# Attention, projection, FFN and two layer norms on one core: projection and FFN share buffers, and the last sum of squares gets another PSUM bank

## The edit

`mix` loses its own buffers for the attention output, the head spreading and the inverse sums; they lie in buffers that `feed` uses later (`first`, `up_room`, `up_hi`, `up_lo`). The up weights are loaded in `mix`'s chunk 1, copied by ScalarE in its last chunk and subtracted by VectorE before the last tile of that chunk. When the last chunk of attention output has been cut, x1's first chunk is read into the same buffer. In `feed`, t_hi and t_lo lie in the buffers of the output weights, and the loads and the split of the up weights are gone. GpSimd issues the scatter of `mix`'s chunk 6 behind the last sum of chunk 7. In `feed` the last sum of squares goes to `ps_u[:, 0, 0, :]`, without the wait for the scaling of the chunk before.

```diff
-    def pe_squares(self, pe, n):
-        pe.wait_ge(self.scaled, n * (NPIECE + 1) + 1)
+    def pe_squares(self, pe, n, bank=None):
+        if bank is None:
+            bank = self.psum[:, 1, :]
+            pe.wait_ge(self.scaled, n * (NPIECE + 1) + 1)
         for tile in range(KT):
             pe.wait_ge(self.squared, n * NPIECE + tile // PIECE + 1)
-            ins = pe.matmul(self.psum[:, 1, :], self.ones, self.squares[:, tile, :], ...)
+            ins = pe.matmul(bank, self.ones, self.squares[:, tile, :], ...)
...
-    def act_root(self, act, n):
+    def act_root(self, act, n, bank=None):
+        bank = self.psum[:, 1, :] if bank is None else bank
...
 def mix(...):
-        att = sb("att", [P, KT, CH], F32)
-        inv = sb("inv", [3 * H, 2, CH], F32R)
-        heads_of = sb("heads_of", [3 * H, KT, P], F32R)
-        heads_in = sb("heads_in", [3 * H, KT, P], F32)
-        parts = sb("parts3", [P, 3, CH], F32R)
+        up_flat = [w[:, :, :].rearrange("p k m -> p (k m)") for w in (up_room, up_hi, up_lo)]
+        heads_in = up_flat[0][0:3 * H, 0:KT * P]...
+        heads_of = up_flat[1][0:3 * H, 0:KT * P]...
+        inv = up_flat[1][0:3 * H, KT * P:KT * P + 2 * CH]...
+        parts = up_flat[2][:, 0:3 * CH]...
+        sums = up_flat[0][:, KT * P:KT * P + CH]
...
 # sync, chunk(c)
                 if more:
                     load_x(c + 1)
+                if c == 1:
+                    sp.wait_ge(inverses_out, DMA)
+                    sp.dma_start(up_room[:, :, :], up).then_inc(up_loaded, DMA)
+                if not more:
+                    sp.wait_ge(a_split, NCH * KT)
+                    sp.dma_start(att[:, :, :], x1[0].rearrange("(k p) t -> p k t", p=P)).then_inc(next_in, DMA)
             chunks(sp, chunk, ZS, 1, 1)
+            sp.wait_ge(next_in, DMA)
...
 # scalar, chunk(c), behind act_root(c - 1)
+                if not more:
+                    act.wait_ge(up_loaded, DMA)
+                    act.wait_ge(inv_spread, NCH * KT)
+                    act.activation(up_hi[:, :, :], up_room[:, :, :], ACT.Copy).then_inc(up_hi_done, 1)
...
 # gpsimd, chunk(c)
                 norm.pool_z(pool, c, z[:, slot, :, :], range(1, 5))
-                if past:
+                if past and more:
                     scatter(c - 1, behind)
                 norm.pool_z(pool, c, z[:, slot, :, :], range(5, KT - 1))
             chunks(pool, chunk, ZS, 1, 1)
             norm.pool_z(pool, NCH - 1, z[:, (NCH - 1) % ZS, :, :], [KT - 1])
-            scatter(NCH - 1, (NCH - 1) % ZS)
+            for n in (NCH - 2, NCH - 1):
+                scatter(n, n % ZS)
...
 # vector, end of chunk(c)
+                else:
+                    dve.wait_ge(up_hi_done, 1)
+                    dve.tensor_tensor(up_lo[:, :, :], up_room[:, :, :], up_hi[:, :, :].bitcast(F32), ALU.subtract).then_inc(up_split, 1)
...
 def feed(...):
-        x = sb("x4", [P, XS, KT, CH], F32)
-        t_hi = sb("t_hi", [P, 2, KT, CH], F32R)
-        t_lo = sb("t_lo", [P, 2, KT, CH], F32R)
-        up_hi = sb("up_hi", [P, KT, FM], F32R)
-        up_lo = sb("up_lo", [P, KT, FM], F32R)
+        x_later = sb("x4", [P, XS - 1, KT, CH], F32)
+        t_hi, t_lo = (w[:, :, :]... for w in (w_hi, w_lo))
...
+        def x_of(c):
+            return x_later[:, c % XS - 1, :, :] if c % XS else first[:, :, :]
...
-            sp.dma_start(up_in[:, :, :], up).then_inc(up_loaded, DMA)
-            load(0)
             sp.dma_start(w_dn[:, :, :, :], down).then_inc(down_in, DMA)
             sp.dma_start(rows[:, 0, :], perm).then_inc(index_in, DMA)
             for c in range(1, NCH):
...
-            act.wait_ge(up_loaded, DMA)
-            act.activation(up_hi[:, :, :], up_in[:, :, :], ACT.Copy).then_inc(up_hi_done, 1)
...
-            norm.act_root(act, NCH - 1)
+            norm.act_root(act, NCH - 1, ps_u[:, 0, 0, :])
...
-            dve.wait_ge(up_hi_done, 1)
-            dve.tensor_tensor(up_lo[:, :, :], up_in[:, :, :], up_hi[:, :, :].bitcast(F32), ALU.subtract).then_inc(up_split, 1)
...
-            pe.wait_ge(up_split, 1)
...
-            norm.pe_squares(pe, NCH - 1)
+            norm.pe_squares(pe, NCH - 1, ps_u[:, 0, 0, :])
```

More of the change, by code:

```diff
@@ L935, in pe @@
         ins.then_inc(self.summed, 1)
-    def pe_squares(self, pe, n):
-        pe.wait_ge(self.scaled, n * (NPIECE + 1) + 1)
+    def pe_squares(self, pe, n, bank=None):
+        if bank is None:
+            bank = self.psum[:, 1, :]
+            pe.wait_ge(self.scaled, n * (NPIECE + 1) + 1)
         for tile in range(KT):
             pe.wait_ge(self.squared, n * NPIECE + tile // PIECE + 1)
-            ins = pe.matmul(self.psum[:, 1, :], self.ones, self.squares[:, tile, :], start=(tile == 0), stop=(tile == KT - 1))
+            ins = pe.matmul(bank, self.ones, self.squares[:, tile, :], start=(tile == 0), stop=(tile == KT - 1))
         ins.then_inc(self.summed, 1)
@@ L957, in act_square @@
         act.activation(self.piece(self.squares, i), self.piece(z, i), ACT.Square).then_inc(self.squared, 1)
-    def act_root(self, act, n):
+    def act_root(self, act, n, bank=None):
+        bank = self.psum[:, 1, :] if bank is None else bank
         act.wait_ge(self.summed, n * 2 + 4)
         act.wait_ge(self.scaled, n * (NPIECE + 1) + 1)
-        act.activation(self.root[:, :], self.psum[:, 1, :], ACT.Sqrt, bias=self.eps[:, :], scale=1.0 / D).then_inc(self.rooted, 1)
+        act.activation(self.root[:, :], bank, ACT.Sqrt, bias=self.eps[:, :], scale=1.0 / D).then_inc(self.rooted, 1)
     def dve_invert(self, dve, n):
@@ L992, with mix @@
 ZS = 3
-def mix(nc, x_chunks, att_o, att_l, inv_parts, spread, w_hi, w_lo, bias_o, places, x1):
+def mix(nc, x_chunks, att_o, att_l, inv_parts, spread, w_hi, w_lo, bias_o, places, x1, up, att, up_room, up_hi, up_lo):
     with ExitStack() as ctx:
@@ L1004, in sem @@
             return ctx.enter_context(nc.semaphore(name))
-        att = sb("att", [P, KT, CH], F32)
-        inv = sb("inv", [3 * H, 2, CH], F32R)
-        heads_of = sb("heads_of", [3 * H, KT, P], F32R)
-        heads_in = sb("heads_in", [3 * H, KT, P], F32)
-        parts = sb("parts3", [P, 3, CH], F32R)
+        up_flat = [w[:, :, :].rearrange("p k m -> p (k m)") for w in (up_room, up_hi, up_lo)]
+        heads_in = up_flat[0][0:3 * H, 0:KT * P].rearrange("p (k q) -> p k q", k=KT)
+        heads_of = up_flat[1][0:3 * H, 0:KT * P].rearrange("p (k q) -> p k q", k=KT)
+        inv = up_flat[1][0:3 * H, KT * P:KT * P + 2 * CH].rearrange("p (s t) -> p s t", s=2)
+        parts = up_flat[2][:, 0:3 * CH].rearrange("p (a t) -> p a t", a=3)
+        sums = up_flat[0][:, KT * P:KT * P + CH]
         a_hi = sb("a_hi", [P, KT, CH], F32R)
@@ L1042, in mix @@
         x1_rows = x1.rearrange("c d t -> (c d) t")
+        up_loaded = sem("up_loaded")
+        up_hi_done = sem("up_hi_done")
+        up_split = sem("up_split")
+        next_in = sem("next_in")
         norm = Norm(nc, ctx, ones[:, :], 1, tile_used, 4, 1)
-        sums = sb("sums3", [P, CH], F32)[:, :]
         block = ctx.enter_context(nc.Block())
@@ L1250, in _, with feed @@
             norm.pe_squares(pe, NCH - 1)
-def feed(nc, x1, perm, up, down, out):
+def feed(nc, x1, perm, first, w_hi, w_lo, up_hi, up_lo, down, out):
     with ExitStack() as ctx:
@@ L1265, in feed @@
         XS = 4
-        x = sb("x4", [P, XS, KT, CH], F32)
-        t_hi = sb("t_hi", [P, 2, KT, CH], F32R)
-        t_lo = sb("t_lo", [P, 2, KT, CH], F32R)
-        up_hi = sb("up_hi", [P, KT, FM], F32R)
-        up_lo = sb("up_lo", [P, KT, FM], F32R)
+        x_later = sb("x4", [P, XS - 1, KT, CH], F32)
+        t_hi, t_lo = (w[:, :, :].rearrange("p k d -> p (k d)").rearrange("p (s k t) -> p s k t", s=2, k=KT) for w in (w_hi, w_lo))
         w_dn = sb("w_dn", [P, FH, MT, FD], F32)
@@ L1279, in feed @@
         index_in = sem("index_in4")
-        up_loaded = sem("up_loaded")
         down_in = sem("down_in")
-        up_hi_done = sem("up_hi_done")
-        up_split = sem("up_split")
         x_loaded = [sem(f"x_loaded4_{i}") for i in range(XS)]
@@ L1294, in feed @@
         norm = Norm(nc, ctx, ones[:, :], 2, z_added, 2, PIECE)
-        up_in = norm.squares[:, 0:KT // 2, :].rearrange("p a c -> p (a c)").rearrange("p (k m) -> p k m", k=KT)
+        def x_of(c):
+            return x_later[:, c % XS - 1, :, :] if c % XS else first[:, :, :]
         block = ctx.enter_context(nc.Block())
@@ L1304, in load @@
                 for i in range(NPIECE):
-                    sp.dma_start(norm.piece(x[:, c % XS, :, :], i),
+                    sp.dma_start(norm.piece(x_of(c), i),
                                  x1[c, i * PIECE * P:(i + 1) * PIECE * P, :].rearrange("(k p) t -> p k t", p=P)).then_inc(x_loaded[c % XS], DMA)
-            sp.dma_start(up_in[:, :, :], up).then_inc(up_loaded, DMA)
-            load(0)
             sp.dma_start(w_dn[:, :, :, :], down).then_inc(down_in, DMA)
@@ L1318, in _ @@
         def _(act):
-            act.wait_ge(up_loaded, DMA)
```

(40 more changed lines are left out.)

## What the kernel has to compute

```python
# x: (2, 2048, 1024) f32, 32 query heads, 8 key/value heads of 32
qkv = x @ w_qkv.T + b_qkv                      # rope on q and k
attn = softmax(causal(q @ k.T / sqrt(32)))     # f32
x = layernorm(x + (attn @ v) @ w_o.T + b_o)    # "projection", gives x1
t = x[:, perm].reshape(4096, 16, 64)           # 16 blocks of 64
t = gelu(einsum('bhd,hdm->bhm', t, up))        # up: (16, 64, 256)
t = einsum('bhm,hmd->bhd', t, down)            # down: (16, 256, 64)
x = layernorm(x + t[:, unperm])                # "FFN"
```

## The kernel as it stood

| | |
|---|---|
| time, median of 3 runs | 3381.06 us (3379.17 to 3383.29) |
| profiled execution | 3372.86 us |
| its span | 3371.1 us, mean granted TensorE clock 0.977 |
| busy: TensorE (PE), VectorE (DVE), ScalarE (ACT), GpSimd (POOL) | 3226.2, 2319.1, 1601.8, 2085.2 us |
| TensorE idle before the FFN's first matmul | 34.29 us |
| x1's first chunk, last piece: issue to landing | 8.17 us |
| copy and subtraction of the up weights in the FFN | 1.91 and 2.29 us |

### Its profile

How to read it: one execution, slowest core, us unless ns; L and a number is a source line. 1 busy time by engine, 2 the same in 40 slices (tenths; PEclk the granted TensorE clock), 3 DMA queues, 4 the chain that set the end, 5 groups by cost and what they waited for, 6 DMA issues and landing times. The chain is left out here.

```text
span 3371.1 us, 51150 instructions
## 1 busy us (share of the span) xinstructions
PE 3226.2 (96%) x18554; PEld 1941.7 (58%) x18554; DVE 2319.1 (69%) x4766; ACT 1601.8 (48%) x3017; POOL 2085.2 (62%) x1455
## 2 busy tenths in 40 slices
PE   8999997999999999999999999999998899995996
PEld 7888885555555555555555555555553688862442
DVE  4323223988888888888888888888885466653885
ACT  3111110565566565566566566566566121214873
POOL 2444443577776776776776776776777255642775
PEclk9999997999999999999999999999999899997998
DMA  5443444010110110120110210210202433414231
GB/s 176 147 126 122 125 119 127 27 52 27 52 52 27 52 52 27 52 52 27 54 50 27 57 47 27 61 44 25 61 21 70 154 123 133 154 50 150 101 125 75
DMA packets 158635, 256.65 MB, mean 76 GB/s; under 512 B 46672, under 2 KB 55120, under 8 KB 156592
## 3 DMA queue, kind: packets, MB, share of 16 engines
q1 hardware_dynamic: 147888, 219.81, 21.2%
q0 software_dynamic: 10496, 33.57, 2.6%
HBM read 153.71 MB, written 98.57 MB: 75 GB/s over the span
## 5 line engine op out<-in xcount | busy, mean ns | idle before, releaser
L663 ACT ACTIVATE probs<-ps_s 128x512 f32<-128x512 f32 (+3 forms) x2560 | 1196.6, 542 | 841.6 <-PE ps_s L827 678.1
L713 POOL TENSOR_TENSOR pairs<-probs 128x1024 f32<-128x1024 f32 (+2 forms) x640 | 1231.6, 1945 | 436.2 <-ACT probs L663 388.1
L741 DVE TENSOR_REDUCE part_max<-ps_m 128x1 f32<-128x512 f32 x1536 | 1000.0, 684 | 81.8 <-PE ps_m L817 81.7
L827 PE MATMUL ps_s<-q_st,k_st 98*128 98x512 f32 (+3 forms) x2560 | 988.2, 399 | 10.7 <-ACT probs L663 6.8
L817 PE MATMUL ps_m<-k_st,q_st 96*128 96x512 f32 (+3 forms) x2560 | 905.7, 377 | 23.9 <-DMA q_st<-qk_halves 20.6
L827 PEld LDWEIGHTS ps_s<-q_st,k_st 98*128 98x128 f32 x2560 | 484.0, 190 | 559.2 <-ACT probs L663 258.4
L838 PE MATMUL ps_o<-probs,v_st 128*32 128x512 f32 (+3 forms) x5120 | 602.4, 542 | 1.9 <-POOL probs L697 1.9
L737 DVE CUSTOM_DVE_ANT_0 ps_m<-ps_m,causal 128x128 f32<-128x128 f32 (+3 forms) x1024 | 496.0, 498 | 126.2 <-PE ps_m L817 123.5
L817 PEld LDWEIGHTS ps_m<-k_st,q_st 96*128 96x128 f32 x2560 | 490.3, 193 | 111.9 <-issue 20.8
L847 PE MATMUL ps_m<-pairs,ones 128*32 128x512 f32 (+1 forms) x2560 | 306.5, 551 | 1.0 <-POOL pairs L713 1.0
L291 DVE SCALAR_TENSOR_TENSOR prod<-ps_qk,bqk,trig 128x512 f32<-128x512 f32 x160 | 109.0, 743 | 264.5 <-PE ps_qk L323 144.4
(11 more groups left out here) (96 smaller groups left out, 3469.9 us busy)
## 6 DMA issues: line engine op xcount, KB each, us to landing
qk_halves<-halves SPq DMA_DIRECT2D x160, 256.0 KB
q_st<-qk_halves SPq DMA_DIRECT2D x64, 512.0 KB, 4.7
q_st<-qk_halves SPq DMA_DIRECT2D x64, 256.0 KB, 3.4
att_o<-o_sb SPq DMA_DIRECT2D x64, 256.0 KB, 2.4
z<-x_chunks SPq DMA_DIRECT2D x8, 2048.0 KB, 13.5
x<-x SPq DMA_DIRECT2D x32, 512.0 KB, 7.1
x_in<-x_chunks SPq DMA_DIRECT2D x7, 2048.0 KB, 11.8
att<-att_o SPq DMA_DIRECT2D x7, 2048.0 KB, 8.6
```

Of the source, the lines that this page charges most:

```text
L663: act.activation(probs[:, x % RING, j, off:CH], ps_s[:, n % SB, off:CH], ACT.Exp, scale=HD ** -0.5).then_inc(exp_done, 1)
L713: pool.tensor_tensor(pairs[:, x // 2 % 2, heads, off:CH], probs[:, (x - 1) % RING, heads, off:CH], probs[:, x % RING, heads, off:CH], ALU. ...
L741: dve.tensor_reduce(part_max[:, j, t, g:g + 1], ps_m[:, bank, 0:w], AX.X, ALU.max).then_inc(m_used, 1)
L827: pe.matmul(ps_s[:, n % SB, off:CH], k_st[0:ROWS + 2, p % 2, kt * P:(kt + 1) * P], q_st[0:ROWS + 2, c, j, off:CH], start=True, stop=True). ...
```

## Measured

New time over old: 0.9952, so close to no change.

The changed kernel took 3365.32 us, the median of 5 runs (3359.72 to 3370.85), against 3381.06 us before, now also the median of 5 (3377.04 to 3386.4). The ratio is 0.9952 with a 95% interval of 0.9938 to 0.9965, that is 11.8 to 21.0 us less. The prediction was 3366.7 us. In the later series of the experiments one execution of the kernel before, of fourteen, took 4397.61 us at a mean granted clock of 0.663, and the ratios leave it out.

What follows compares the result with a forecast made beforehand. TensorE was taken to set the pace inside both stages, the change acting where it stands still: the seam and the last chunk's normalisation. Terms 10.3 + 1.0 + 3.0 = 14.3 us less gave 3366.7 us, range 3363 to 3371.

Steps and rivals of the forecast that it cites:

- The early reads: Seam between projection and FFN: with reads and weight splits done in the projection, TensorE starts at about 3058.0, 10.3 us less.
- The step behind it: FFN start: t_hi can start at 3055.5, and TensorE at about 3055.5 + 1.06 + 1.24 + 0.2 = 3058.0.
- no engine was late with its first instruction: Seam, part of the strongest way to miss: the other engines start their code late, for 2 us more.
- The down weights landed 4.8 us behind their issue: FFN start: first in the queue, taken to land like the up weights, 4.8 us after 3055.5, at 3060.3.
- they would only just be in time: FFN start: down weights needed after the first up pair (2.93 us), at 3060.9, against 3060.3; this barely fits.
- The splits in the projection cost nothing: Last projection chunk: ScalarE is free for 27 us and VectorE waits several us per tile for TensorE, so no cost.
- The scatter's new place: Last projection chunk: moving chunk 6's scatter frees GpSimd, whose three sums end at 3018.5 instead of 3019.45, 1.0 us less.
- The last sum of squares: FFN's last chunk: in the free bank it starts at about 3336.5, ends at 3346.6 rather than 3349.64, 3.0 us less.
- The sum: Whole kernel: 10.3 + 1.0 + 3.0 = 14.3 us less, so 3366.7 us; faster by over 0.2% at 0.95.

## Afterwards

### Why the prediction was right, and where its sizes were off

The main cause of the 15.7 us (3381.06 to 3365.32 us, ratio 0.9952, 0.9938 to 0.9965) is that the FFN's first matmul no longer waits for anything that is read behind the barrier: the up weights and x1's first chunk are read, and the weights split, during the projection. TensorE starts 2.4 us behind the FFN's first instruction, where it had waited 12.8 us. With these early reads and splits alone the kernel was 9.8 us faster (5.4 to 13.9 us by the interval of the ratio; the medians are 3374.61 us and 3382.23 us).

**The early reads, forecast 10.3 us: right.** The chains measure 10.4 us. The step behind it, that the start then waits only for the split of x1's first piece, its high part t_hi (1.06 us) and its low part t_lo (1.24 us), held; no engine was late with its first instruction. The gain is not a sum of two gains. With x1's first chunk put back behind the barrier TensorE started at 10.9 us, with the up weights put back there at 10.45 us: either one alone recovers only 1.9 or 2.3 us, since the other branch is nearly as long (8.5 us until the chunk has landed, or 4.9 us for the weights, 1.9 for the copy and 2.3 for the subtraction). The down weights landed 4.8 us behind their issue, as forecast. That they would only just be in time was a misreading: it took them to be needed one pair of up products (2.93 us) behind the first matmul, but the first down product starts 5.7 us behind it (5.8 us in the kernel before), 8.1 us behind the FFN's first instruction, so some 3 us were to spare.

**The splits in the projection cost nothing: right for the change as made, not by itself.** VectorE and ScalarE had the idle time that the prediction counted, but VectorE's subtraction held up GpSimd. In the changed kernel a sum on GpSimd took 3.27 us beside it, in a stretch with room for it; with the up weights put back behind the barrier, and so no subtraction there, the same sum took 1.28 us. With the scatter left in its old place the same subtraction stretched a scatter instruction from 0.96 to 2.86 us and put the sum of z 5.0 us behind the last addition instead of 3.1; with the subtraction moved to where GpSimd is idle it was 3.15 us again. So the scatter's new place also protects the early split. The Trainium skill, "SBUF — State Buffer", section "Who interferes with whom", says that a VectorE instruction with two inputs in SBUF contends with a GpSimd instruction that reads SBUF. The 3.27 us agree. The section also infers that descriptor generation is spared by such an instruction. Here the instruction of an indirect transfer took 2.86 us beside it, so the instruction as a whole was not spared; whether its descriptors or its reading of the row numbers waited, no run separates.

**The scatter's new place, forecast 1.0 us: right in its mechanism, too small.** In the projection's last chunk the scatter of the chunk before no longer stands ahead of GpSimd's last sums, on which TensorE's sum of z (the values before the norm) waits. That sum starts 1.0 us sooner behind VectorE's last addition, 2.14 us instead of 3.14. What the term left out is TensorE's clock during the sum of z and the sum of squares behind it. With a pause of 2.2 us before it the sum ran at a granted clock of 1.00 (2.4 GHz) and took 1.13 us; behind the old pause of 3.2 us it ran at 0.55, most of it at the 1.2 GHz level, and took 1.93 us. All four profiles with the new order have 1.12 to 1.13 us there, all four with the old one 1.93 to 2.08 us. The squares' sum that follows starts at 1.2 GHz either way and took 9.29 to 9.42 us against 9.18 to 10.09, partly by chance. Between the last addition (the row of VectorE that adds the last tile) and the root (ScalarE's, of the squares' sum), with the new order alone, 15.11 us were measured instead of 17.69: 2.6 us, and 1.9 to 2.6 us over the profiles. The Trainium skill, "TensorE: Matmul & The Clock Gate", section "What's actually happening", says that the throttled state is the default and that activity releases it; the granted clock, 0.50 to 0.55 behind the pauses of 2.5 and 3.2 us of the kernel before and 1.00 some 6 us into the sum of squares, agrees.

**The last sum of squares, forecast 3.0 us: right in its mechanism, too small.** In a free bank the FFN's last sum of squares need not wait until the chunk before is scaled. The matmuls start 9.4 us behind the last addition instead of 13.7. The prediction took their length from the projection, 10.09 us; they took 8.77 us, so the root came 4.1 us sooner (18.16 us instead of 22.22). Against the other three executions that kept the wait (23.75, 23.79 and 22.23 us) and the other three without it (18.15, 17.38 and 17.50 us) the gain is 4.1 to 6.4 us, by the level of the clock in both. The wait is all of it: in the free bank with the wait kept the root came at 22.23 us, as in the old bank.

**The sum.** The parts measure 10.4 + 2.6 + 4.1 = 17.1 us where 14.3 us were forecast; the timed medians give 15.7 us, with an interval (11.8 to 21.0 us) that holds both. The forecast gain is 2.8 us under the measured parts and only 1.4 us under the difference of the medians; with executions of the changed kernel from 3359.72 to 3370.85 us, that nearness is partly luck. The two profiled spans differ by only 7.5 us, since the changed kernel reached its last projection addition at 3026.07 us and the one before at 3016.36 us, nearly all of it from stages that are the same. Over all eight profiles (us):

| kernel | execution | last projection addition at | from there to the end |
|---|---|---|---|
| before | 3372.86 | 3016.36 | 354.7 |
| whole change | 3365.32 | 3026.07 | 337.5 |
| early reads and splits alone | 3381.91 | 3033.28 | 346.9 |
| scatter's new place alone | 3382.89 | 3027.66 | 353.5 |
| free bank alone | 3380.40 | 3028.79 | 349.9 |
| whole change, x1's first chunk read late | 3377.86 | 3031.53 | 344.6 |
| whole change, up weights read late | 3371.68 | 3025.75 | 344.2 |
| early reads, subtraction moved, free bank with the wait | 3366.91 | 3020.74 | 344.5 |

The early reads alone give 7.8 us here and not 10.4, as in that execution the held-up scatter cost 1.1 us before the root in the projection, and in the FFN's last chunk the root came 1.5 us later (23.75 against 22.22 us).

### What to carry to other kernels

Where a barrier stands between two stages, find what the first matmul behind it needs, and fetch and prepare all of it ahead of the barrier: of two branches of almost the same length, removing one is worth little (1.9 or 2.3 us here), and removing both is worth the whole (10.4 us). When a sum waits only because its bank is still read by others, give the last one a bank that is free by then. A small gain at the end of a long kernel is read from the stretch itself, from one landmark to the next, since the spans of two executions can differ by more for other reasons; and before work is moved beside GpSimd, look at what shares its time with VectorE.

### What the runs showed of the hardware that was not expected

The granted clock at the start of the attention came up at two different times with the same code. In the kernel before and in one other profile it rose some 35 us behind the first matmul of the stage (567.7 to about 603, and 571.7 to about 607), in the six others 47 to 49 us behind it. Until then TensorE ran at 0.50. From that first matmul to the last addition of the projection it was 2448.6 and 2449.1 us in the two with the early rise and 2454.8 to 2461.5 us in the six others. The step is visible within 20 row maxima of VectorE: from the 21st to the 41st it took 18.2 and 18.4 us in the two and 23.6 to 24.0 us in the six, so the later rise cost 5.2 to 5.8 us. In four of the six another 4.2 to 7.0 us arose between the last row maximum and the projection; in these TensorE's granted clock was 0.53 to 0.71 in the ten microseconds from 2590 us on, and 0.83 to 1.00 in the other four. Together with the start of the attention this puts the last addition of the projection anywhere from 3016.4 to 3033.3 us over eight profiles, more than the whole gain of this change. Why the clock comes up at the one time or the other was not tried. Within the projection, from its fourth to its last addition, all eight executions agree within 0.02 us.

A subtraction on VectorE of 2.28 us stretched an indirect transfer's instruction on GpSimd from 0.96 to 2.86 us, and a sum of GpSimd from 1.30 to 3.27 us, by 1.9 and 2.0 us, and was not longer itself than in the kernel before (2.29 us).
